# Eight cores, four layers of attention and feed-forward: the own-tile attention stages in another order, without warming matmuls

## The edit

All `warm` calls inside the own stages go (7 in `a1`, 6 in `a2`, 17 between the halves of `a2` and `a3`, 6 in `a3`, counted in matmuls); the 8 warming matmuls at the head of the own stages stay. In `a2` and `a3` the second half's first maxima leave the first half's score loop and come after it, in `open_maxima`, together with the heads, the output projection and `place`; the last four maxima come inside the second half's loop. VectorE takes the moments and the first normalisation of `f2` and `f3` before the last maxima. The transposes of `f2` and of the second half stand later in TensorE's order. In `a1` ScalarE takes the second group of maxima ahead of the fourth exponential.

```diff
+    def scalar_step(self, act, t, g, early=False):      # a1: early=True
+        if g == 3 and early:
+            self.take_max(act, t, 1)
         self.exponent(act, t, g)
-        if g == 3:
+        if g == 3 and not early:
             self.take_max(act, t, 1)
...
 # TensorE
-        a1.warm(pe, 0, 3)
...
-        def switch(a, m):
-            a.weigh(pe, 0, 3)
-            if m < 5:
-                a.max_scores(pe, 1, m)
-            a.turn_heads(pe, 0, 0)
-            if m < 6:
-                a.max_scores(pe, 1, m + (m < 5))
-                a.warm(pe, 1, 4)
-            a.turn_max(pe, 1, 0)
-            a.warm(pe, 1, 2)
-            if m < 7:
-                a.max_scores(pe, 1, 6)
-            a.turn_heads(pe, 0, 1)
+        def open_maxima(a):
+            a.max_scores(pe, 1, 0)
+            a.place(pe, 1, 1)
+            a.max_scores(pe, 1, 1)
+            a.turn_heads(pe, 0, 0)
+            a.max_scores(pe, 1, 2)
+            a.turn_heads(pe, 0, 1)
+            a.max_scores(pe, 1, 3)
+            a.turn_out(pe, 0)
+            a.project_out(pe, 0)
+            a.turn_max(pe, 1, 0)
+            a.max_scores(pe, 1, 4)
         def second_loop(a, g):
             a.tensor_step(pe, 1, g)
-            if g == 0:
-                a.max_scores(pe, 1, 7)
-                a.turn_out(pe, 0)
-            if g == 1:
-                a.project_out(pe, 0)
-            if g == 2:
+            if g < 3:
+                a.max_scores(pe, 1, 5 + g)
+            if g == 3:
                 a.turn_max(pe, 1, 1)
...
+        a2.scores(pe, 0, 0)
+        a2.max_scores(pe, 0, 7)
+        for g in range(1, 4):
+            a2.scores(pe, 0, g)
+        a2.weigh(pe, 0, 0)
+        a2.turn_max(pe, 0, 1)
+        a2.turn(pe, 1)
+        a2.query(pe, 1)
...
+        a2.scores(pe, 0, 7)
+        a2.place(pe, 1, 0)
+        a2.weigh(pe, 0, 3)
+        open_maxima(a2)
...
-        a2.warm(pe, 1, 4)
         a3.turn(pe, 0)
-        a2.turn_out(pe, 1)
+        a2.turn_heads(pe, 1, 1)
         a3.query(pe, 0)
-        a2.project_out(pe, 1)
-        a2.warm(pe, 1, 5)
         a3.place(pe, 0, 0)
         a3.place(pe, 0, 1)
-        a3.warm(pe, 1, 2)
-        for g in range(4):
-            a3.max_scores(pe, 0, g)
-        a3.warm(pe, 0, 4)
+        a3.max_scores(pe, 0, 0)
+        a2.turn_out(pe, 1)
+        a3.max_scores(pe, 0, 1)
+        a2.project_out(pe, 1)
+        a3.max_scores(pe, 0, 2)
+        a3.max_scores(pe, 0, 3)
+        a3.turn_max(pe, 0, 0)
         a3.max_scores(pe, 0, 4)
         a3.max_scores(pe, 0, 5)
-        a3.turn_max(pe, 0, 0)
-        a3.warm(pe, 0, 2)
-        f2.turn(pe, 1)
         for g in range(PAIRS):
             a3.tensor_step(pe, 0, g)
-            if g == 0:
+            if g == 1:
+                f2.turn(pe, 1)
+                a3.max_scores(pe, 0, 6)
+            if g == 2:
                 f2.multiply(pe, 1)
-                a3.max_scores(pe, 0, 6)
-            if g == 1:
                 a3.max_scores(pe, 0, 7)
-            if g == 2:
-                a3.turn(pe, 1)
             if g == 3:
                 a3.turn_max(pe, 0, 1)
+            if g == 4:
+                a3.turn(pe, 1)
+            if g == 5:
                 a3.query(pe, 1)
...
+        a3.place(pe, 1, 0)
+        a3.weigh(pe, 0, 3)
+        open_maxima(a3)
...
 # VectorE, a2 and a3 alike
+        open_maxima(a2)                 # head_max 0, 1, heads 0, head_max 2, heads 1, head_max 3, split_max, add_out
+        f2.take_moments(chain, dve, 0)
         a2.head_max(dve, 1, 4)
-        a2.take_heads(chain, dve, 0, 0)
         a2.head_max(dve, 1, 5)
...
-        f2.take_moments(chain, dve, 0)
         f2.normalise(chain, dve, 0)
+        rest_of_maxima(a2)              # head_max 6, 7, split_max
         f2.quantise(chain, dve, 0)
         f2.add(chain, dve, 0)
         a3.take_moments(chain, dve, 0)
         a2.take_heads(chain, dve, 1, 0)
-        a2.take_heads(chain, dve, 1, 1)
         a3.normalise(dve, 0)
+        a3.split(chain, dve, 0)
+        a2.take_heads(chain, dve, 1, 1)
...
```

More of the change, by code:

```diff
@@ L2013, in tensor_step @@
             self.weigh(pe, t, g // 2 - 1)
-    def scalar_step(self, act, t, g):
+    def scalar_step(self, act, t, g, early=False):
+        if g == 3 and early:
+            self.take_max(act, t, 1)
         self.exponent(act, t, g)
-        if g == 3:
+        if g == 3 and not early:
             self.take_max(act, t, 1)
@@ L2509, in _ @@
         keys2.tensor_values(pe)
+        a1.turn_max(pe, 0, 0)
         a1.max_scores(pe, 0, 4)
         a1.max_scores(pe, 0, 5)
-        a1.turn_max(pe, 0, 0)
-        a1.warm(pe, 0, 2)
         a1.max_scores(pe, 0, 6)
@@ L2555, in _ @@
         a1.turn_max(pe, 1, 0)
-        a1.warm(pe, 1, 2)
         a1.turn_heads(pe, 0, 1)
         for g in range(PAIRS):
-            second_loop(a1, g)
+            a1.tensor_step(pe, 1, g)
+            if g == 0:
+                a1.max_scores(pe, 1, 7)
+                a1.turn_out(pe, 0)
+            if g == 1:
+                a1.project_out(pe, 0)
+            if g == 2:
+                a1.turn_max(pe, 1, 1)
             if g == 5:
@@ L2607, in _ @@
         a2.max_scores(pe, 0, 6)
-        for g in range(PAIRS):
-            a2.tensor_step(pe, 0, g)
-            if g == 0:
-                a2.max_scores(pe, 0, 7)
-            if g == 1:
-                a2.turn(pe, 1)
-            if g == 2:
[L2617 to L2630, removed]
+        a2.scores(pe, 0, 0)
[6 more added lines that the diff above has]
+        a2.query(pe, 1)
+        a2.scores(pe, 0, 4)
+        a2.scores(pe, 0, 5)
+        a2.weigh(pe, 0, 1)
+        a2.scores(pe, 0, 6)
+        a2.weigh(pe, 0, 2)
+        a2.scores(pe, 0, 7)
+        a2.place(pe, 1, 0)
+        a2.weigh(pe, 0, 3)
+        open_maxima(a2)
         for g in range(PAIRS):
@@ L2637, in _ @@
             if g == 7:
+                a2.turn_heads(pe, 1, 0)
                 f2.multiply(pe, 0)
         a2.weigh(pe, 1, 3)
-        a2.turn_heads(pe, 1, 0)
+        a3.turn(pe, 0)
         a2.turn_heads(pe, 1, 1)
-        a2.warm(pe, 1, 4)
-        a3.turn(pe, 0)
-        a2.turn_out(pe, 1)
         a3.query(pe, 0)
-        a2.project_out(pe, 1)
-        a2.warm(pe, 1, 5)
         a3.place(pe, 0, 0)
         a3.place(pe, 0, 1)
-        a3.warm(pe, 1, 2)
-        for g in range(4):
-            a3.max_scores(pe, 0, g)
-        a3.warm(pe, 0, 4)
+        a3.max_scores(pe, 0, 0)
[5 more added lines that the diff above has]
+        a3.turn_max(pe, 0, 0)
         a3.max_scores(pe, 0, 4)
         a3.max_scores(pe, 0, 5)
-        a3.turn_max(pe, 0, 0)
-        a3.warm(pe, 0, 2)
-        f2.turn(pe, 1)
         for g in range(PAIRS):
             a3.tensor_step(pe, 0, g)
-            if g == 0:
+            if g == 1:
+                f2.turn(pe, 1)
+                a3.max_scores(pe, 0, 6)
+            if g == 2:
                 f2.multiply(pe, 1)
-                a3.max_scores(pe, 0, 6)
-            if g == 1:
                 a3.max_scores(pe, 0, 7)
-            if g == 2:
-                a3.turn(pe, 1)
             if g == 3:
                 a3.turn_max(pe, 0, 1)
+            if g == 4:
+                a3.turn(pe, 1)
+            if g == 5:
                 a3.query(pe, 1)
[L2675 to L2681, removed]
+        a3.place(pe, 1, 0)
+        a3.weigh(pe, 0, 3)
+        open_maxima(a3)
         for g in range(PAIRS):
@@ L2732, in _ @@
         a1.take_max(act, 0, 0)
[L2734 to L2741, removed]
         for g in range(PAIRS):
-            a1.scalar_step(act, 0, g)
+            a1.scalar_step(act, 0, g, early=True)
         a1.take_values(act, 0, 1)
@@ L2749, in _ @@
         for g in range(PAIRS):
-            a1.scalar_step(act, 1, g)
+            a1.scalar_step(act, 1, g, early=True)
             if g == 0:
@@ L2777, in _, with open_second @@
         a2.take_max(act, 0, 0)
[L2780 to L2784, removed]
+        def open_second(a):
+            a.stack(act, 1, 0)
+            a.take_values(act, 0, 1)
+            a.stack(act, 1, 1)
+            a.take_out(act, 0)
+            a.take_max(act, 1, 0)
+        for g in range(4):
+            a2.exponent(act, 0, g)
+        a2.take_max(act, 0, 1)
+        a2.copy_turned(act, 1)
+        for g in range(4, PAIRS):
+            a2.exponent(act, 0, g)
+            if g == 5:
+                a2.take_values(act, 0, 0)
+        open_second(a2)
         for g in range(PAIRS):
             a2.scalar_step(act, 1, g)
-            if g == 0:
-                a2.take_out(act, 0)
             if g == 6:
                 f2.copy_turned(act, 0)
+        a3.copy_turned(act, 0)
         a2.take_values(act, 1, 1)
-        a3.copy_turned(act, 0)
-        a2.take_out(act, 1)
         a3.stack(act, 0, 0)
         a3.stack(act, 0, 1)
+        a2.take_out(act, 1)
         a3.take_max(act, 0, 0)
-        f2.copy_turned(act, 1)
         for g in range(PAIRS):
             a3.scalar_step(act, 0, g)
-            if g == 2:
+            if g == 1:
```

(49 more changed lines are left out.)

## What the kernel has to compute

```python
x = x + xattn0(layernorm(x), ctx);  x = x + ffn0(layernorm(x))   # 32 experts with a capacity over all rows
x = x + xattn1(layernorm(x), ctx, mask);  x = x + ffn1(layernorm(x))   # 8 experts, nearest centroid
x = x + xattn2(layernorm(x), ctx)   # rotary, causal
x = x + ffn2(layernorm(x))          # ternary weights, quantised input
x = x + xattn3(layernorm(x), ctx, key_mask)
x = x + ffn3(layernorm(x))          # 16 experts, top 4
# attention: 16 heads of 8; softmax(q k^T / sqrt(8)) v, then the output projection
```

## The kernel as it stood

| what | value |
|---|---|
| time, median of 3 (lowest to highest) | 421.73 us (420.68 to 423.98) |
| profiled execution, its own time | 425.93 us |
| its span on the slowest core (core 5) | 423.6 us |
| spans of the eight cores | 414.0 to 423.6 us |
| TensorE busy | 371.5 us (88%) |
| VectorE busy | 251.5 us (59%) |
| ScalarE busy | 260.2 us (61%) |
| mean granted TensorE clock, core 5 | 0.972 |
| warming matmuls of the own stages (line 2006) | 36 of 128x512 |

### Profiler output for the unedited kernel

The page is one execution under the profiler, slowest core; times in us unless marked ns, Lnnn a source line. Parts: engine busy times, 40 slices in busy tenths (PEclk is TensorE's granted clock), DMA queues, the critical chain, the costliest instruction groups (busy, mean ns, idle before and its releaser), DMA issues. The chain is left out here.

```text
span 423.6 us, 9272 instructions; the slowest of 8 cores (414.0 to 423.6 us)
## 1 busy us (share of the span) xinstructions
PE 371.5 (88%) x3298; PEld 273.6 (65%) x3298; DVE 251.5 (59%) x805; ACT 260.2 (61%) x602; POOL 145.7 (34%) x302
## 2 busy tenths in 40 slices
PE   3597999999998987999997998898888598999996
PEld 1373566665664643578895656887654256999996
DVE  5883777777777733359475753777474855332122
ACT  5174887887886884686764557324453256775763
POOL 7456273573452110539975531240012000000000
PEclk9598999999999999999999999999699989999999
DMA  6423546356457400650201597121400000000000
GB/s 172 129 78 76 141 125 188 105 161 160 135 152 177 176 2 5 147 237 2 74 2 55 115 309 283 39 74 20 182 0 2 2 2 2 2 2 2 9 1 6
DMA packets 39781, 37.60 MB, mean 89 GB/s; under 512 B 3717, under 2 KB 36664, under 8 KB 38712
## 3 DMA queue, kind: packets, MB, share of 16 engines
q1 hardware_dynamic: 39736, 37.01, 29.8%
HBM read 29.78 MB, written 7.21 MB: 87 GB/s over the span
## 5 line engine op out<-in xcount | busy, mean ns | idle before, releaser
L701 DVE TENSOR_REDUCE a_nmax<-bank 128x2 f32<-128x512 f32 x128 | 82.6, 687 | 30.5 <-PE bank L417 29.9
L636 ACT ACTIVATE a_probs<-bank 128x512 f32<-128x512 f32 x128 | 70.1, 609 | 16.2 <-PE bank L440 15.5
L417 PE MATMUL bank<-ks,qs 96*128 96x256 bf16 x256 | 49.7, 275 | 5.6 <-DMA ks<-a_k_dram 4.8
L440 PE MATMUL bank<-qs,ks 128*128 128x256 bf16 x256 | 49.2, 276 | 2.2 <-ACT qs L604 2.2
L2239 PE MATMUL bank<-xnT,expert_weights 128*128 128x128 f32 x384 | 50.9, 277 | 0.0
L2239 PEld LDWEIGHTS bank<-xnT,expert_weights 128*128 128x128 f32 x384 | 46.5, 192 | 0.7 <-issue 0.4
L1863 DVE TENSOR_REDUCE h_nmax<-bank 128x2 f32<-128x512 f32 (+1 forms) x48 | 29.5, 641 | 14.5 <-PE bank L1848 10.2
L458 PE MATMUL bank<-a_probs,vaug 128*32 128x256 f32 x512 | 35.1, 393 | 2.4 <-ACT a_probs L636 2.4
L1713 POOL TENSOR_SCALAR h_wide<-h_st 128x1 f32<-128x1 f32 x14 | 2.8, 202 | 97.7 <-DVE h_st L1707 97.6
L1929 ACT ACTIVATE own_probs<-bank 128x512 f32<-128x512 f32 (+1 forms) x48 | 26.3, 561 | 15.3 <-PE bank L1918 15.1
L440 PEld LDWEIGHTS bank<-qs,ks 128*128 128x128 bf16 x256 | 21.0, 97 | 18.4 <-ACT a_probs L636 7.4
(11 more groups left out here) (333 smaller groups left out, 777.1 us busy)
## 6 DMA issues: line engine op xcount, KB each, us to landing
expert_weights<-in_f_weights SPq DMA_DIRECT2D x8, 1024.0 KB, 11.4
expert_weights<-in_f_weights SPq DMA_DIRECT2D x8, 792.0 KB, 6.7
ks<-a_k_dram SPq DMA_DIRECT2D x32, 96.0 KB, 4.0
expert_weights<-in_f_weights SPq DMA_DIRECT2D x4, 768.0 KB, 11.2
qs<-a_q_dram SPq DMA_DIRECT2D x14, 192.0 KB, 3.3
a_k_dram<-a_parts SPq DMA_DIRECT2D x8, 192.0 KB, 2.1
a_q_dram<-a_parts SPq DMA_DIRECT2D x7, 192.0 KB, 2.1
ks<-a_k_dram SPq DMA_DIRECT2D x6, 192.0 KB, 3.2
```

The source lines that it names most:

```text
L417: i = pe.matmul(bank[:, t * S:(t + 1) * S], q[:, t * P:(t + 1) * P], k, start=True, stop=True)
L440: i = pe.matmul(bank[:, t * S:(t + 1) * S], k[:, t * P:(t + 1) * P], q, start=True, stop=True)
L636: act.activation(probs[:, h % (2 * QUARTER), :], c.psum[SCB[(H * b + h) % len(SCB)]][:, :], ACT.Exp, scale=SCALE).then_inc(exp_done, 1)
L701: dve.tensor_reduce(nmax[:, h // 8, :, h % 8], c.psum[MAXB[h % 2]][:, :].rearrange("p (t k) -> p t k", t=2), AXX, ALU.max, negate=True).th ...
```

## On the chip

Run time went up by 1.0%.

The changed kernel took 429.37 us (median of 4, lowest 427.67) against 422.86 us before (median of 4). One of the four executions, at 463.76 us, had one die at a lower clock (0.79 to 0.80 against 0.95 to 0.96) and is left out of the ratio, which is thus not the quotient of these medians. The ratio is 1.0104, 95% interval 1.0053 to 1.0155, which on 422.86 us is 4.4 us slower (2.2 to 6.6).

What follows compares the result with a forecast made beforehand. No engine is full in the moved stages; one chain through TensorE, VectorE and ScalarE sets the end. Terms: -4.0 waits, -1.5 warming matmuls, +2.5 exposed maxima, +1.0 clock, sum -2.0 us; predicted 419.7 us, range 415.5 to 424.5.

Steps and rivals of the forecast that it cites:

- 4.0 of the 5.1 us of waits are gained: Three TensorE waits for tiles VectorE has not normalised (1.54, 1.29, 2.23 us): 4.0 of 5.1 us counted as gained.
- The maxima become exposed for 2.5 us: Second and third attention: second-half maxima leave the first score loops; two pairs of reductions become exposed, adding 2.5 us.
- The clock costs 1.0 us and the expert stages stay as they are: Without warming matmuls, more stretches at 1.2 GHz add 1.0 us on the chain; expert stages unchanged.
- The warming matmuls take 1.5 us on the chain: Of 36 warming matmuls (9 us in all), most fill gaps; six counted on the chain, so removal gains 1.5 us.
- The rival, a low clock through 326 to 354 us with about 428 us: Clock stays low there, some 8 us added on the chain, about 428 us; slower by over 1% had chance 0.18.

## Looking back

### Why the prediction was wrong

The forecast was 419.7 us, a gain of 2.0 us; the change cost 4.4 us instead (1.0104 times the time before, 1.0053 to 1.0155). The main cause is the new order of the halves of the second and third attention: with the halves alone put back, the changed kernel took 0.9999 (0.9969 to 1.0030) of the time before; with the halves alone changed in the kernel before, 1.0111 (1.0068 to 1.0155). Within that order it was not separated whether the maxima taken out of the first loop cost the time, or the feed-forward's first normalisation set ahead of the last maxima.

By the traces a large part of the loss comes through TensorE's clock, which falls at worse places behind the new order. Between the second attention's first score and the last experts the slowest core took 68.95 us against 63.89: the same 512 matmuls took 50.7 us in place of 45.2, while idle time and warming matmuls together stayed at 18.2 us against 18.7. With the halves alone changed, the one core whose clock stayed up from the third attention's first transpose on took 98.2 us from there to the end, where the kernel before took 97.4 to 98.1, and the seven others took 101.2 to 104.4. No run held the clock up by itself, so how the loss divides between the clock and the exposed maxima is read from traces and not shown by a run.

Point by point:

- **"4.0 of the 5.1 us of waits are gained": failed.** The waits were for VectorE's normalised tiles. The first of them, 1.54 us, left its place, but 1.71 us now stand ahead of the third attention's first transpose. From the second attention's first score to that transpose the changed kernel took 26.4 us against 28.4 (medians of the cores), and with the halves put back it took 26.3, so the new halves have no part in this gain of 2 us. The other two waits, 1.29 and 2.23 us, both stood between the third attention's first two transposed maxima, and that stretch went from 8.04 to 8.17 us. One transpose still waited for VectorE there, 2.03 us now, and the clock fell to 0.58. Moving what waits is no gain where VectorE, busy for 6.45 of those 8.16 us, has the same work ahead of it.
- **"The maxima become exposed for 2.5 us": the place was right, the price stays open.** The three stretches in which they lie grew by 2.25 (second attention), 1.75 and 1.05 us (third), 5.05 us in all, as the heads' normalisation, the split and the transposed maxima stand in the same chain. But what stands behind got shorter. In the second attention the 2.25 us are followed by a stretch that fell by 2.59 us. In the third, the changed kernel took 15.4 us from the second to the fourth transposed maxima, against 13.4 with the halves put back; from the fourth to the end the new order takes 67.55 us at full clock (one core each in two runs) against 68.50 in the old. That leaves about 1 us net, an estimate from these differences. With the warming matmuls kept it was up to 2.6 us: the best core of the full new order took 191.1 us for the own stages, the two best with the halves put back 188.5, though at 1.2 GHz for longer (13.7 us against 6.8).
- **"The clock costs 1.0 us and the expert stages stay as they are": failed, and by the most.** From the third attention's last transposed maxima to the end the time grew from 68.50 to 71.15 us: 1.6 us ahead of the first expert matmul (6.51 to 8.12) and 1.0 us in the experts (61.99 to 63.03). Against the 67.55 us of the new order at full clock, the low clock costs 3.6 us there. TensorE idled for 0.96 and 0.77 us around these maxima, then ran at 1.2 GHz (granted clock 0.56 over 8.1 us) and into the experts, where it is never idle and every slow matmul counts: 80 in 10 us against 89. The Trainium skill tells in "TensorE: Matmul & The Clock Gate", section "A second HAM failure mode: psum-queue depth-cycling", of a kernel in which short idle times between groups of matmuls made the clock swing between its levels. This trace is in line with it, with the two waits just named ahead of the fall; but waits of 0.45, 0.77 and 0.74 us some 15 us earlier were followed by 12 us at the full level.
- **"The warming matmuls take 1.5 us on the chain": not borne out as a gain.** Leaving them out of the old order alone cost 0.8% (1.0043 to 1.0118). With the rest of the change in place and the halves as before, the kernel took 1.0013 with them and 0.9999 without: there they were worth nothing that can be measured. Put back into the full change they did not help either (1.0138).
- **The experts of the first feed-forward stage were not in the forecast at all, and gained.** Up to the second attention's first score they took 30.89 us against 32.35, in each kernel with the new place of `choose_nearest`, behind the attention's heads. Before, TensorE waited for the heads behind it:

```profile
266.41 0.41 PE L1963 MATMUL bank<-ident,x 128*128 128x128 f32 x2 [1.81 <-DVE h_o L1973]
```

and after:

```profile
262.68 0.41 PE L1963 MATMUL bank<-ident,x 128*128 128x128 f32 x2 [0.35 <-DVE h_o L1973]
```

- **The rival, a low clock through 326 to 354 us with about 428 us:** near the measured time, with its mechanism in part. On the slowest core the clock was low from 319 to 326 and from 329 to 336 us, where the third attention's first two stretches grew by 1.1 and 0.1 us, at full level from 336 to 353, and low again from there into the experts, mostly past the rival's window, where the time grew by 2.65 us.

Added up, the medians of the cores give -1.5 (first experts and first attention), -1.5 (second attention's first half), -2.6 (to the third attention), +2.25, +1.1, +0.1, +1.75, +1.05 and +2.65 us, a net of +3.3 us beside the 3.7 us by which the own stages as a whole grew. The -2.6 and the +2.25 belong together, as one is made up for by the other.

### What to carry to other kernels

Work that one engine does in the shade of another's loop brings its whole chain (scores, reduction, split, transpose, copy) onto the path when it is taken out, so look at what stands behind it before pricing it: 5.05 us of growth in three stretches came to an estimated 1 to 2.6 us net here. A wait in front of an instruction is gained only if the engine that it waits for gets done earlier, so follow that engine's queue before counting it. Idle time of a kernel with filling matmuls is compared only after these are taken out of its busy time. And judge a low clock by where it falls: 8.5 us of it between the third attention's first two transposed maxima, where TensorE was busy for 5.32 of 8.49 us, cost 1.1 us (in the old order without warming matmuls, against 7.40 us at full clock); 10.2 us of it from the last transposed maxima into a stage of back-to-back matmuls cost 3.6 us.

### What the runs showed of the hardware

Between kernels, the time at 1.2 GHz in sum and the loss don't go together: the changed kernel with its halves put back spent 23.9 us per core at the lower level and took the time of the kernel before, which spent 13.7. Within one kernel they did: with the halves alone in the new order, the core with 3.4 us at 1.2 GHz took 189.8 us for the own stages, two with 10.2 us 191.8 and 191.9, and two with 20.5 us 196.0. The same program on eight cores fell to the lower level at different places: in the changed kernel one core of eight, the slowest, ran the start of the first attention low and took 33.8 us for it against 32.4 on the others; in the old order without warming matmuls four of eight did (33.7 against 32.3), and in the changed kernel with its halves put back three of eight (33.8 against 32.4). With its three warming matmuls there, no core of the profiled executions did.
